# A transformer block with an LSTM on one core: the first block's attention reordered into four tiles, and the second block's rotary step moved to GpSimd

### What does this kernel compute?

```python
x = x + attn(cond(x, cond_1024, weight), w_qkv, w_proj, q_gain)     # x: [16, 128, 128]
x = x + ffn(lstm(x, cond_1024, Wx, Wh, b), clip_x, clip_down, w_gate, w_up, w_down)

def attn(x, w_qkv, w_proj, q_gain):        # 16 query heads, 4 key heads, head_dim 8
    q, k, v = split(x @ ternary(w_qkv).T)
    q, k = rotary(rms_norm(q)), rotary(rms_norm(k))
    q = q * q_gain
    p = softmax(causal(q @ k.T / sqrt(8)))
    return rms_norm(p @ v) @ ternary(w_proj).T

def lstm(x, h0, Wx, Wh, b):                # 128 steps, one after the other
    a = x[:, t] @ Wx + b + h @ Wh
    i, f, o = sigmoid(a[:, :384]); g = tanh(a[:, 384:])
    c = f * c + i * g;  h = o * tanh(c)
```

### Which lines change?

Block 0's attention now goes tile by tile. The keys of each batch row are transposed into the diagonal blocks of a 128 x 128 matrix (`kT_0`, zeros elsewhere), so that one full matmul scores four heads at once; each tile has its own bank, its own maxima, exponentials, weighting and turn. The result is turned by TensorE (`turn_tile`), and no longer by VectorE's transpose. Block 0's values are computed by TensorE straight into the rows where they are used (`values_0`). Splitting of the maxima goes to GpSimd, as do block 1's rotary turn and scaling by the head norms; the diagonal key blocks are copied to `kT` for the later blocks. The scale of the LSTM's gates is computed between block 0's head norms, and the scaling of `Wh` goes ahead of the split of q and k on ScalarE. Block 1's head norms on VectorE move behind block 0's attention. The number of idle matmuls in some places changes.

```diff
 # TensorE
             modulate(1)
             idle(24, 7)
+            values_0()
             pe.wait_ge(wmax_read, 1)
+            emptied[4] = [(modT_ready, 2)]
+            for h in range(2):
+                idle(1, KEY_BANKS_0[h])
+            stacks_ready(0, 0)
+            transpose_keys_0(0)
             transpose_queries(0, 0)
             transpose_queries(0, 1)
-            transpose_keys(0)
+            stacks_ready(0, 1)
+            transpose_keys_0(1)
             transpose_queries(0, 2)
             transpose_queries(0, 3)
...
-            idle(3, 0)
             pe.wait_ge(masks, 1)
-            score_rows(0, 0, 0)
-            score_rows(0, 0, 1)
+            score_rows_0(0)
+            score_rows_0(1)
             project_qkv(1, 0)
+            score_rows_0(2)
+            score_rows_0(3)
             project_qkv(1, 1)
-            idle(5, 7)
-            for T in range(TILES):
-                lowered_queries(0, T)
-            idle(3, 1)
-            score_cols(0, 0, 0)
-            score_cols(0, 0, 1)
+            lowered_queries(0, 0)
+            lowered_queries(0, 1)
+            score_cols_0(0)
+            lowered_queries(0, 2)
+            score_cols_0(1)
+            lowered_queries(0, 3)
             pe.wait_ge(v0_ready, TB)
-            for g in range(KV):
-                weigh_0(g)
+            weigh_0(0)
+            score_cols_0(2)
+            weigh_0(1)
+            score_cols_0(3)
+            turn_tile(0, 0)
+            weigh_0(2)
+            turn_tile(0, 1)
+            weigh_0(3)
...
+            turn_tile(0, 2)
+            turn_tile(0, 3)
+            claim(5)
+            values_1()
             modulate(2)
...
-            values_1()
-            modulate(3)
-            project_qkv(2, 0)
-            project_qkv(2, 1)
...
-            idle(10, 0, keep=True)
+            project_qkv(2, 0)
+            project_qkv(2, 1)
...
+            idle(3, 0, keep=True)
             turn_block(0)
             idle(2, 0, keep=True)
-            pe.wait_ge(modT_ready, BLOCKS)
             project_0(0)
             project_0(1)
...
             ins.then_inc(preact, 1)
+            modulate(3)
+            def values_0():
+                claim(5)
+                for bt in range(B):
+                    for g in range(KV):
+                        ins = E.matmul(bank[5][head_rows(g), bt * HD:(bt + 1) * HD], modT[:, 0, bt, :],
+                                       tw_out[:, NQK + g * HD:NQK + (g + 1) * HD], start=True, stop=True, tile_position=(0, STACK * g))
+                ins.then_inc(v0_psum, 1)
+            def transpose_keys_0(h):
+                out = bank[KEY_BANKS_0[h]][:, :].bitcast(F16).rearrange("p (b g s) -> p b g s", g=KV, s=ROWS)
+                for i in range(TILES // 2):
+                    for g in range(KV):
+                        ins = E.transpose(out[head_rows(g), TB * i:TB * (i + 1), g, :], k_stack[:, 0, h * TILES // 2 + i, g, :], ident_h[:, :])
+                ins.then_inc(keysT_psum, 1)
+            def score_rows_0(T):
+                pe.wait_ge(keysT_ready, T // 2 + 1)
...
+                for i in range(TB):
+                    E.matmul(out[:, i * P:(i + 1) * P], qT[:, 0, TB * T + i, :, :].rearrange("p j q -> p (j q)"),
+                             kT_0[:, TB * T + i, :, :].rearrange("p g k -> p (g k)"), start=(i == 0), stop=True, skip_group_check=True)
+                E.matmul(out[:, :], diag_w[:, (BLOCKS - 1) * ROWS:], mask_0[:, 0, :].unsqueeze(1).broadcast_to([P, TB * KV, ROWS]),
+                         start=False, stop=True, skip_group_check=True).then_inc(scores, 1)
 # ScalarE
             ins.then_inc(sin_0, 1)
-            values_0(0)
-            values_0(1)
             values_0_spread()
-            upper(0, 0, 0)
-            upper(0, 1, 0)
-            upper(0, 0, 1)
-            upper(0, 1, 1)
-            keys_out(0)
-            queries_out(0, 2, 2)
-            qkv_out(1, 0)
-            qkv_out(1, 1)
-            square(1)
-            lowered_out(0, 0)
-            lowered_out(0, 2)
-            for n in range(6):
-                trig(1, n)
-            for g in range(KV):
-                exps(0, 0, g)
             scale = ac.alloc_register("gate_scale")
             ac.wait_ge(factor_ready, 1)
...
             A.activation(wh_hi[:, :], wh_sb[:, :], ACT.Copy).then_inc(wh_cast, 1)
+            for h in range(2):
+                upper(0, h, 0)
+                upper(0, h, 1)
+            keys_out_0(0)
+            queries_out(0, 1, 2)
+            keys_out_0(1)
+            queries_out(0, 3, 2)
+            qkv_out(1, 0)
+            lowered_out(0, 0)
+            qkv_out(1, 1)
+            lowered_out(0, 1)
+            exps_0(0)
+            exps_0(1)
+            square(1)
+            yT_out(0, 1)
+            exps_0(2)
+            exps_0(3)
+            yT_out(0, 3)
...
-            for n in range(6, 2 * HD):
-                trig(1, n)
...
             def values_0_spread():
-                ac.wait_ge(v_tok_ready, 2)
+                ac.wait_ge(v0_psum, 1)
...
+            y_scale(0, 0)
+            y_scale(0, 2)
             square(2)
+            ynT_out(0)
             for h in range(2):
                 upper(1, h, 0)
-            y_scale(0, 0)
-            y_scale(0, 2)
-            ynT_out(0)
-            for h in range(2):
                 upper(1, h, 1)
 # VectorE
-            head_norms(0)
+            for n in range(QK_OPS):
+                head_norm(0, n)
+                if n < 6:
+                    gate_factor(n)
...
-            for T in range(TILES):
-                turn_0(T)
             modulated(2)
-            turn_add(1, 0)
-            turn_add(1, 1)
-            for h in range(2):
-                scale_heads(1, h)
...
             residual_0(0)
             residual_0(1)
+            for n in range(7, QK_OPS):
+                head_norm(1, n)
+            sum_squares(2, 0)
+            sum_squares(2, 1)
+            modulated(3)
+            lower(1, 0)
+            lower(1, 1)
 # GpSimd
             for T in range(TILES):
-                normalise_0(T)
+                max_parts_0(T)
+            turn_cos_1(0)
+            turn_cos_1(1)
+            turn_sin_1(0)
+            turn_sin_1(1)
...
             row_norms(0)
+            for h in range(2):
+                turn_add_1(h)
+            for h in range(2):
+                scale_heads_1(h)
+            gp.wait_ge(keysT_ready, 2)
+            gp.wait_ge(rotated, 4)
+            for g in range(KV):
+                G.tensor_copy(kT[head_rows(g), :, 0:ROWS], kT_0[head_rows(g), :, g, :]).then_inc(keys_kept, 1)
+                gp.wait_ge(keys_kept, g + 1)
             max_parts(1, 0)
```

More of the change, by code:

```diff
@@ L242, in adaln_attention_lstm_ffn @@
         qkv_ready_v = sem("qkv_ready_v")
-        v_tok_ready = sem("v_tok_ready")
+        v0_psum = sem("v0_psum")
+        keys_kept = sem("keys_kept")
         v0_ready = sem("v0_ready")
@@ L284, in adaln_attention_lstm_ffn @@
         ynT_psum = sem("ynT_psum")
+        bias_turned = sem("bias_turned")
+        proj_turned = sem("proj_turned")
         ynT_ready = sem("ynT_ready")
@@ L380, in batch, with lowered @@
             return TB * c + i if k == 0 else per_unit(k) * u + TB * i + c
+        def lowered(n):
+            return TILES + n
         def weighed(n):
@@ L388, in adaln_attention_lstm_ffn @@
         PADS = 4 + TB
[L391 to L398, removed]
-        QT_HALF = {0: (0, 0, 0, 0), 1: (0, 1, 0, 1), 2: (1, 0, 0, 0), 3: (1, 0, 0, 0)}
[L400 to L404, removed]
+        LIN_BANKS = (4, 4, 4, 4)
+        QKV_BANKS = {0: (0, 1), 1: (5, 6), 2: (2, 3), 3: (5, 6)}
+        QKV_COUNT = (1, 3, 5, 7)
+        QKV_DVE = {(0, 1): 1}
+        QKV_W = {0: NQK, 1: NQK, 2: NQK, 3: NQK}
+        KEY_BANKS = {1: 5, 2: 7, 3: 7}
+        KEY_BANKS_0 = (2, 1)
+        QT_BANKS = {0: (3, 0, 6, 7), 1: (6, 6, 7, 7), 2: (7, 7, 7, 7), 3: (7, 7, 7, 7)}
+        QT_HALF = {0: (0, 0, 0, 0), 1: (0, 1, 0, 1), 2: (1, 0, 0, 0), 3: (1, 0, 0, 0)}
+        ROW_BANKS = {0: (2, 3, 0, 7), 1: (2, 3, 4, 5), 2: (2, 3, 4, 5), 3: (2, 3, 4, 5)}
+        MQ_BANKS = {0: (2, 3, 0, 7), 1: (6, 7, 6, 7), 2: (7, 7, 7, 7), 3: (7, 7, 7, 7)}
+        COL_BANKS = {0: (4, 1, 5, 6), 1: (2, 3, 4, 5), 2: (2, 3, 4, 5), 3: (2, 3, 4, 5)}
+        PV_BANKS = {0: (2, 3, 0, 7), 1: (6, 7, 2, 3), 2: (6, 6, 6, 6), 3: (6, 6, 6, 6)}
+        TURN_BANKS = {0: (4, 1, 5, 6), 1: (6, 5, 6, 4), 2: (6, 6, 6, 6), 3: (6, 6, 6, 6)}
         YN_BANKS = {0: (6, 7), 1: (6, 6), 2: (6, 6), 3: (6, 6)}
@@ L480, in count_out @@
             return counts
[L482 to L487, removed]
+        QT_COUNT = count_out({(0, 1): 1, (0, 3): 1} | {(1, T): 1 for T in QT_OUT_1} | {(k, T): 1 for k in (2, 3) for T in range(TILES)},
+                             {(0, 0): 1, (0, 2): 1} | {(1, T): 1 for T in QT_OUT_1_DVE})
+        MQ_COUNT = count_out({(0, 0): 1, (0, 1): 1} | {(k, T): 1 for k in (1, 2, 3) for T in range(TILES) if MQ_OUT_AT[k][T] is not None},
```

(174 more changed lines are left out.)

135 lines of the change are left out of this document (65 added, 70 removed).

### What does the profiler show before the change?

One profiled execution on the slowest core, in us unless ns is written; L12 is line 12 of the kernel. 1 busy time (PEld: TensorE's weight loads), 2 busy tenths in 40 slices (PEclk: granted clock), 3 DMA queues, 4 the chain that ended last, 5 costly groups with the idle time before them and its releaser, 6 DMA issues.

```text
span 311.9 us, 9540 instructions
## 1 busy us (share of the span) xinstructions
PE 267.6 (86%) x3648; PEld 159.4 (51%) x3648; DVE 230.1 (74%) x1099; ACT 173.0 (55%) x552; POOL 41.2 (13%) x84
## 2 busy tenths in 40 slices
PE   6878878998999899989999899998978787887973
PEld 2436654665566555665556565645534344433420
DVE  4886984788787878778668677655557766877995
ACT  6555962775666776758444575554323423224942
POOL 6722240000001000000010000001000000000653
PEclk9999978799999999999968999999999999999999
DMA  4600000000000000000000000000000000000004
GB/s 110 198 1 2 4 2 0 2 5 2 2 4 2 2 3 2 2 3 3 2 0 3 2 2 3 3 2 0 2 3 0 2 2 2 0 2 1 2 0 135
DMA packets 3917, 4.05 MB, mean 13 GB/s; under 512 B 1184, under 2 KB 2720, under 8 KB 3872
## 3 DMA queue, kind: packets, MB, share of 16 engines
q1 hardware_dynamic: 3504, 3.28, 3.8%
q10 hardware_dynamic: 368, 0.16, 0.2%
HBM read 2.40 MB, written 1.05 MB: 11 GB/s over the span
## 4 chain that ended last, share of the span: by engine, by line
PE 40%; DVE 36%; ACT 13%; issue 7%; POOL 2%; DVEq 0%; POOLq 0%; ACTq 0%
PE bank L1355 15%; PE bank L1419 6%; DVE h_hi L1927 5%; DVE prod L1918 5%; DVE gates_sb L1921 5%; ACT gates_sb L966 5%; DVE neg_max L1684 5%; ACT tanh_c L971 4%; ACT bank L971 2%; PE bank L1121 2%; DVE h_lo L1932 2%; PE bank L1175 1%; PE bank L1257 1%; PE bank L1252 1%; PE bank L1264 1%
## 5 line engine op out<-in xcount | busy, mean ns | idle before, releaser
L1419 PE MATMUL bank<-ident_b,zero_w 128*128 128x512 bf16 x271 | 79.1, 386 | 0.0
L966 ACT ACTIVATE gates_sb<-bank 128x64 f32<-128x64 f32 x128 | 28.7, 224 | 65.1 <-PE bank L1355 62.6
L1355 PEld LDWEIGHTS bank<-h_hi,wh_hi 128*128 128x128 f16 x508 | 23.1, 97 | 72.3 <-DVE h_hi L1927 65.8
L1355 PE MATMUL bank<-h_hi,wh_hi 128*128 128x16 f16 x508 | 32.8, 173 | 22.6 <-DVE h_hi L1927 21.3
L1918 DVE SCALAR_TENSOR_TENSOR prod<-gates_sb 128x32 f32<-128x32 f32 x128 | 24.3, 190 | 26.1 <-ACT gates_sb L966 21.4
L971 ACT ACTIVATE tanh_c<-gates_sb 128x16 f32<-128x16 f32 x88 | 19.0, 216 | 24.7 <-DVE gates_sb L1921 22.2
L1355 PE MATMUL bank<-h_lo,wh_hi 128*128 128x16 f16 x508 | 32.5, 172 | 0.0
L1355 PE MATMUL bank<-h_hi,wh_lo 128*128 128x16 f16 x508 | 31.1, 169 | 0.0
L1419 PEld LDWEIGHTS bank<-ident_b,zero_w 128*128 128x128 bf16 x271 | 21.8, 98 | 17.6 <-issue 8.4
L767 ACT ACTIVATE probs<-bank,gain_max 128x512 f32<-128x512 f32 (+1 forms) x44 | 29.4, 675 | 1.5 <-PE bank L1130 0.6
L1684 DVE TENSOR_REDUCE neg_max<-bank 128x4 f32<-128x384 f32 (+3 forms) x44 | 27.7, 636 | 0.9 <-PE bank L1088 0.9
(11 more groups left out here) (252 smaller groups left out, 485.7 us busy)
## 6 DMA issues: line engine op xcount, KB each, us to landing
xT_sb<-xT SPq DMA_DIRECT2D x4, 256.0 KB, 4.6
outT<-probs SPq DMA_DIRECT2D x3, 256.0 KB, 2.5
wh_sb<-Wh SPq DMA_DIRECT2D x1, 256.0 KB, 2.7
wx_sb<-Wx SPq DMA_DIRECT2D x1, 256.0 KB, 4.7
outT<-probs SPq DMA_DIRECT2D x2, 128.0 KB, 3.1
ffn_nat<-w_down SPq DMA_DIRECT2D x1, 176.0 KB, 2.9
ffn_nat<-w_gate SPq DMA_DIRECT2D x1, 128.0 KB, 3.2
ffn_nat<-w_up SPq DMA_DIRECT2D x1, 128.0 KB, 2.9
```

The costliest lines, as they stand in the source:

```text
L966: A.activation(gates_sb[:, now, 0:GATES * B], bank[(t // BANK_STEPS) % 2][:, slot:slot + GATES * B], ACT.Tanh, scale=scale).then_inc(gates ...
L1355: ins = E.matmul(bank[dst][:, col:col + B], w[:, g * P:(g + 1) * P], h[:, part, :], start=False, stop=True, skip_group_check=True)
L1419: E.matmul(bank[1 - ((t + 1) // BANK_STEPS) % 2][:, :], zero_w[:, :], ident_b[:, :].unsqueeze(1).broadcast_to([P, 4, P]), start=False, sto ...
```

### How long did it take before?

| | |
|---|---|
| time, median of 3 runs | 311.63 us (311.49 to 314.26) |
| the profiled execution | 313.74 us, its span 311.9 us |
| mean granted TensorE clock (1 = 2.4 GHz) | 0.973 |
| busy: TensorE, VectorE, ScalarE, GpSimd | 86%, 74%, 55%, 13% of the span |
| first tanh of the gates (step 0) starts at | 53.50 us |
| granted clock 8 to 18, 18 to 21, 21 to 24.3, 24.3 to 29.6, 29.6 to 41.5 us | 1.00 in each |
| granted clock 41.5 to 46.5 us, 46.5 to 53.5 us | 0.62, 0.79 |

### What did the forecast say?

The prediction took the chain of waits through VectorE ahead of the LSTM's first step as the bound; 4.0 us added, 5.5 removed and 2.2 for the clock gave +0.7, 312.3 us, range 308.8 to 317.0.

### Did it help?

Slower: a run takes 1.4% more time than it did.

The changed kernel takes 317.40 us (median of 4 runs, 317.03 to 317.91); the kernel before, timed with it, 312.94 us (4 runs, 311.49 to 314.36). The ratio is 1.0144, 95% interval 1.0078 to 1.021: slower by 1.4%, and 0.4 us above the range that was given.

What follows compares the result with a forecast made beforehand.

Steps and rivals of the forecast that it cites:

- The late start of the split: Ahead of the LSTM, ScalarE begins splitting q and k near 23.3 us instead of 19.25, 4.0 us later.
- The lower clock after TensorE's wait: After TensorE idles from 21 to 24.5 us, half clock for some 5 us of work costs about 2.2 us.
- The tile pipeline: Block 0's attention, first maximum to last normalised tile, takes 13.5 us instead of 17.8, limited by TensorE and ScalarE in turn.
- The tail: Behind block 0's attention, before the first LSTM step: stays 11.5 us, as ScalarE's first tanh waits for GpSimd's scaling.
- The sum to the first tanh: Everything ahead of the LSTM's first step: 4.0 - 5.5 + 2.2 = +0.7 us.
- a removal of 5.5 us: Term for what the change saves ahead of the first step; block 0's attention ends near 40.5 us, 1.5 us earlier.
- the wider key copies: Full-width key copies ahead of block 0's attention tiles, said to add 1.2 us.
- the 128 steps and the feed-forward part stay: From the LSTM's first step at 53.5 us on, nothing changes; the change acts only ahead of it.
- The strongest way to slower: TensorE stays at the lower clock through block 0's whole tile pipeline, adding another 5 us: 317 us; slower given chance 0.28.

### Why was the prediction wrong?

The main cause of the slowdown is the place of one small piece of work. Block 0's value matmuls stand on TensorE behind 24 idle matmuls, ScalarE's list has their spreading ahead of the split of q and k, and so ScalarE idles 5.17 us and TensorE 4.06 us behind it. With the value matmuls alone put ahead of the idle ones the first step began at 49.84 us instead of 55.40 (53.50 in the kernel before), and the kernel took 313.35 us instead of 317.40. The second cause is block 1's norms, put last on VectorE: with them alone moved earlier the first step began at 51.87 us and the kernel took 314.58 us. With both moved, and GpSimd's copies of the keys too, it took 309.53 us, 0.9967 of the kernel before (interval 0.9924 to 1.0011). The changed kernel was not timed again beside these runs, so what one move is worth in the whole time is less sure than the starts of the steps.

The prediction foresaw that main cause and priced it nearly right. It failed in two other places: it let the 128 steps stay as they were, where 2.1 us were lost in the first seven, and the sum up to the first step was added up wrongly, 0.7 us late where 1.9 us were measured. Of the 5.1 us between the forecast of 312.3 us and the 317.40, a further 1.3 lie in the base: the kernel before was taken at 311.63 us (3 runs), and its median with the fourth run is 312.94.

- **The late start of the split, said to cost 4.0 us: right in mechanism, mis-sized.** The split began 4.7 us later (23.92 against 19.25), 0.7 more than was said. The value matmuls make 0.5 of that: they took 1.26 us, and not the 0.79 of block 1's values that the forecast took over. The two are not the same number of matmuls. The kernel writes 16 x 4 = 64 for block 0 and 8 x 2 x 2 = 32 for block 1, and the trace shows each of these f32 matmuls as two records, so 128 and 64; the forecast set 64 matmuls against 64 records. Another 0.3 us came from the idle matmuls, which began that much later.
- **The lower clock after TensorE's wait, said to cost 2.2 us: right.** Granted clock 0.58 from 24.3 to 29.6 us; with the gap filled by idle matmuls, and ScalarE's wait left as it was, the first step came 2.4 us earlier against the transposes, and the kernel took 315.03 us, 2.4 us less.
- **The tile pipeline, said to take 13.5 us instead of 17.8 from the first maximum to the last normalised tile: nearly right.** It took 14.8 us at the partly lowered clock, and 13.8 where the clock was kept. The pipeline itself does save 3 to 4 us.
- **The tail, said to keep its 11.5 us because ScalarE's first tanh waits for GpSimd: right.** From the last normalised tile to the first tanh took 11.2 us (44.20 to 55.40), with a wait of 3.52 us for GpSimd in it. But it was taken as a fixed cost: with block 1's norms moved earlier that wait was gone, and the first step began 3.5 us earlier.
- **The sum to the first tanh, said to be 0.7 us late, was 1.9 us late, and its own terms do not give 0.7.** It enters a removal of 5.5 us, by which the pipeline would end 1.5 us earlier than before. But the pipeline's terms are 17.8 - 13.5 = 4.3 us saved, less 1.2 us that the wider key copies were said to add. With the 4.0 us of the late split the last tile then ends 0.9 us later, and with 2.2 us for the clock the first step is 3.1 us late, 314.7 us. The 1.2 us seem to have been taken off where they had to be added. The measured parts do give the 1.9 us: 4.7 us for the late split, 0.4 us more from the split to the first maximum, 2.9 us less from there to the last normalised tile (the lower clock is within these two), and 0.3 us less behind it.
- **The step that failed: "the 128 steps and the feed-forward part stay".** They did not. Another 2.1 us were lost in the first seven steps, 1.0 of them in step 0. GpSimd's copies of the keys, which the diff adds behind its scaling, fell into step 0, and VectorE's product and cell update took 0.51 and 0.62 us against 0.19 and 0.17; with the copies alone moved ahead they took 0.19 and 0.17 us again, step 0 took 1.73 us instead of 2.74, and the kernel took 316.09 us. The Trainium skill, on the page "SBUF — State Buffer", section "SBUF: two separate sides", says that GpSimd instructions and VectorE instructions with two SBUF inputs take a shared pair of ports in turns, each for its whole instruction. The traces agree, as the same two operations fall back to 0.19 and 0.17 us without the copies. Another 0.9 us were lost in step 1, and they go with the clock. The same 29 matmuls fill that step in all these kernels; with the values alone or the norms alone moved it took 2.66 and 2.60 us, at a granted clock of 0.50 in both. Here it is in the kernel before, in the changed one, and with all three moves, one line each in this order (stretch from tanh to tanh and its length; busy us and count of matmuls, weight loads, VectorE, ScalarE, GpSimd; then the granted clock, DMA share, GB/s):

```profile
55.26:57.03 1.77, 1.77 (x29) 1.33 (x29) 1.25 (x8) 1.25 (x4) 0.00 (x0) 0.80 0.00 0
58.14:60.80 2.66, 2.66 (x29) 1.95 (x29) 1.58 (x9) 1.36 (x4) 0.00 (x0) 0.50 0.00 0
50.01:51.77 1.76, 1.76 (x29) 1.29 (x29) 1.24 (x8) 1.25 (x4) 0.00 (x0) 0.98 0.04 9
```

- **The strongest way to slower, a clock that stays low through the whole pipeline (317 us), was not what happened**, and that its time is near the measured one is luck. From 29.6 to 41.5 us the clock was 0.90 on average, and from there to the first step 1.00; the pipeline took 14.8 us and not 5 us more than was said.

What stays open: what made the clock fall for step 1. TensorE had been idle for 4.39 us before that step's matmuls in the changed kernel; but with the norms moved it had been idle for 1.66 us and the clock in step 1 was 0.50 all the same, and with all three moves for 1.64 us and the clock was 0.98. Also open is why part of a gain ahead of step 0 does not reach the end. With the value matmuls moved the first tanh came 5.56 us earlier and the last one 4.42 (283.21 against 287.63); the stretch from 120 to 150 us, for one, shows a granted clock of 0.94 with the values moved and 1.00 in the changed kernel.

### What carries over to other kernels?

Where engines run lists in order, look up for each new producer what stands ahead of it on its engine, idle work included, and for each new consumer what stands behind it; a small piece of work at the wrong place held up two engines here for 4 to 5 us. Work moved to an idle engine is not free where it falls together with the steps of a tight chain: count its instructions into those steps, or put them where both engines have room. When a duration is taken over from one group of small matmuls to another, count both groups in the same unit, matmuls or records. A gap made in a busy engine can cost twice, once as the wait and once as the lower clock behind it (about 2.4 us after 4.06 us of idling here).

### What did the runs show of the hardware that was not expected?

- GpSimd copies of only 32 partitions (0.77 us each, 3.08 for four; 2.61 for the four when they stood earlier) stretched VectorE operations on 128 x 16 and 128 x 32 elements from 0.17 and 0.19 us to 0.62 and 0.51 us.
- Block 0's 64 value matmuls with 8 columns each took 1.26 us, 20 ns each, and block 1's 32 with 32 columns each 0.76 us, 24 ns each: a quarter of the columns saved little, and the count decided.
- The same kernel before ran from 309.3 to 318.0 us on one chip, and its profiled execution had a stretch of 15 us at a granted clock of 0.79 in the middle of its steps, which the changed kernel's had not.
